# Unmasked attention: the value products of two steps together, at the beginning of every second step

### Which function is being tuned?

```
# q, k, v: (4 batches, 16 heads, 1024 rows, 8 wide), q and k rotated
scores = einsum('bhqd,bhkd->bhqk', q, k) / sqrt(8)
attn = softmax(scores, axis=-1)
ao = einsum('bhqk,bhkd->bhqd', attn, v)
```

### What was edited?

Before, TensorE runs the value products of step n-1 at the end of step n. Now it runs none in even steps; at the beginning of each odd step from 3 on it runs those of steps n-3 and n-2, ahead of the step's scores. ScalarE copies the output bank of a finished half at the start of step 1 of the next half, not after step 0. The last two products stand after the loop. Buffers stay as they are.

```diff
@@ TensorE
             for n in range(STEPS):
+                if n % 2 == 1 and n > 2:
+                    values(n - 3)
+                    values(n - 2)
                 if n % NT == 0:
                     pe.wait_ge(max_in, 16 * GH * (n // NT + 1))
                 scores(n, 0)
@@
                     turn_max(n // NT + 1)
-                if n > 0:
-                    values(n - 1)
+            values(STEPS - 2)
             values(STEPS - 1)
             turn_raw(HALVES - 1)
@@ ScalarE
             for n in range(STEPS):
+                if n % NT == 1 and n > NT:
+                    take_raw(n // NT - 1)
                 if n >= NP:
                     act.wait_ge(pv_done, n - NP + 1)
@@
-                if n % NT == 0 and n > 0:
-                    take_raw(n // NT - 1)
```

### Where does the old version spend its time?

How to read it: one execution, slowest core, us unless ns; L and a number is a source line. 1 busy time by engine, 2 the same in 40 slices (tenths; PEclk the granted TensorE clock), 3 DMA queues, 4 the chain that set the end, 5 groups by cost and what they waited for, 6 DMA issues and landing times. The chain is left out here.

```text
span 2314.4 us, 35514 instructions
## 1 busy us (share of the span) xinstructions
PE 2049.4 (89%) x12848; PEld 1177.8 (51%) x12848; DVE 1574.2 (68%) x3062; ACT 1249.4 (54%) x2370; POOL 570.2 (25%) x589
## 2 busy tenths in 40 slices
PE   5759999999999984746999999999999699999997
PEld 3335555555555543522333333333333289999997
DVE  3457888888888863756888888888888234444443
ACT  2314555555555551112777777777777546555664
POOL 0005777778778782121000000000000000000000
PEclk9758999999999996865999999999999889999999
DMA  6752222322322103561110011000100100000000
GB/s 190 227 154 61 64 51 65 70 51 58 77 51 52 47 15 125 219 235 47 36 35 24 24 31 39 24 24 27 44 24 1 53 10 15 15 15 15 15 10 14
DMA packets 62826, 136.23 MB, mean 59 GB/s; under 512 B 12825, under 2 KB 30593, under 8 KB 62145
## 3 DMA queue, kind: packets, MB, share of 16 engines
q1 hardware_dynamic: 62656, 134.03, 19.4%
HBM read 78.89 MB, written 54.53 MB: 58 GB/s over the span
## 5 line engine op out<-in xcount | busy, mean ns | idle before, releaser
L1229 DVE TENSOR_REDUCE f_part_max<-f_ps_m 128x2 f32<-128x1024 f32 x512 | 602.3, 1220 | 147.3 <-PE f_ps_m L1117 144.8
L1209 ACT ACTIVATE f_probs<-f_ps_s 128x512 f32<-128x512 f32 x1024 | 529.0, 605 | 182.2 <-PE f_ps_s L1146 182.2
L865 ACT ACTIVATE a_probs<-a_ps_s 128x512 f32<-128x512 f32 (+3 forms) x768 | 351.8, 491 | 357.2 <-PE a_ps_s L741 252.0
L886 DVE TENSOR_REDUCE a_part_max<-a_ps_w 128x1 f32<-128x512 f32 (+3 forms) x768 | 385.3, 550 | 96.5 <-PE a_ps_w L688 74.8
L592 POOL TENSOR_TENSOR a_sums<-a_sums,a_probs 128x512 f32<-128x512 f32 (+3 forms) x384 | 376.4, 1009 | 15.3 <-ACT a_probs L865 13.7
L1146 PE MATMUL f_ps_s<-f_q,f_k 64*128 64x512 f32 x1024 | 353.2, 472 | 10.4 <-ACT f_probs L1209 6.2
L1146 PEld LDWEIGHTS f_ps_s<-f_q,f_k 64*128 64x128 f32 x1024 | 142.0, 185 | 337.1 <-ACT f_probs L1209 257.7
L739 PE MATMUL a_ps_s<-a_many,a_one 97*128 97x512 f32 (+3 forms) x768 | 302.9, 415 | 8.1 <-DMA a_many<-a_rows 3.2
L686 PE MATMUL a_ps_w<-a_one,a_many 96*128 96x512 f32 (+3 forms) x768 | 283.9, 412 | 27.7 <-DMA a_one<-k1h 20.8
L1159 PE MATMUL f_ps_o<-f_probs,f_v 128*32 128x512 f32 x2048 | 273.3, 606 | 0.0
L2046 PE MATMUL e_ps_y<-e_w,e_hid 128*128 128x128 f32 x2048 | 239.4, 275 | 0.0
(11 more groups left out here) (183 smaller groups left out, 2044.8 us busy)
## 6 DMA issues: line engine op xcount, KB each, us to landing
a_many<-q1h SPq DMA_DIRECT2D x32, 512.0 KB, 6.6
q1h<-q_hi SPq DMA_DIRECT2D x16, 512.0 KB, 2.7
q1l<-q_lo SPq DMA_DIRECT2D x16, 512.0 KB, 3.7
a_many<-q1l SPq DMA_DIRECT2D x16, 512.0 KB, 8.6
y<-a_y SPq DMA_DIRECT2D x32, 256.0 KB, 2.0
m_y<-y SPq DMA_DIRECT2D x4, 2048.0 KB, 7.9
v<-m_v_ext SPq DMA_DIRECT2D x4, 2048.0 KB, 8.2
f_v<-v SPq DMA_DIRECT2D x16, 512.0 KB, 3.2
```

The source lines that it names most:

```text
L865: nc.scalar.activation(probs[:, k % NP, j, lo:HALF], ps_s[:, (GH * k + j) % NS, lo:HALF], ACT.Exp, scale=scale).then_inc(exp_done, 1)
L886: dve.reduce_max(part_max[:, i, j, kk:kk + 1], ps_w[:, bank, 0:width], AX.X).then_inc(work_free, 1)
L1209: nc.scalar.activation(probs[:, n % NP, j, :], ps_s[:, m % NS, :], ACT.Exp, scale=scale).then_inc(exp_done, 1)
L1229: dve.reduce_max(part_max[:, h % 2, i, 2 * pair:2 * pair + 2, kk], ps_m[:, place["max", u] % NW, :, :], AX.X).then_inc(max_taken, 1)
```

### How fast was the old version?

| | value |
|---|---|
| median of the runs | 2310.68 us |
| the profiled execution, its own time | 2316.17 us |
| its span in the profile | 2314.4 us |
| TensorE busy | 2049.4 us (89%) |
| VectorE busy | 1574.2 us (68%) |
| ScalarE busy | 1249.4 us (54%) |
| exponentials of this attention (L1209) | 1024, 605 ns each |
| its max reductions (L1229) | 512, 1220 ns each |

### Did it help?

Slower: a run takes 2.5% more time than it did.

The changed kernel takes 2372.03 us (median of 6 runs, 2365.08 to 2378.22), the kernel before 2313.76 us in the same comparison (2307.89 to 2318.22). The ratio is 1.0252, with a 95% interval of 1.0226 to 1.0278: 58.3 us slower.

The account below looks back on a forecast made before the run. It took the unmasked attention to be bound by a loop through TensorE and ScalarE, not by summed work: 24.9 us a half against 23.2, +54 us in full, taken as +43, giving 2354 us, range 2318 to 2380.

Parts of the forecast that it names:

- That little is saved: Unmasked attention: no work removed, only the values' wait on ScalarE (33.1 us in 492) and one switch per two steps.
- That an odd step becomes a long loop and an even step cannot make up for it: Unmasked attention, scores 3 to scores 3: odd step 3.56 us, even at least 2.07; 5.63 a pair against 5.40.
- The 2.07: Even step of the unmasked attention: time in us of ScalarE's four exponentials, below which the step cannot go.
- That VectorE makes it worse: Unmasked attention: VectorE starts late in odd steps, the even step's second max unit waits; pair near 5.9 us.
- The sum over a half (eight steps): Unmasked attention: 23.7 us plus some 0.9 and 0.3 for turns, 24.9 against 23.2; in full +54 us.
- the turns of the sums and of the maxima: Added to each half of the unmasked attention: some 0.9 us for the sums, 0.3 for the maxima.
- The 23.2: Present time in us of a half (eight steps) of the unmasked attention, from 743 us in 32 halves.
- The discount from 54 to 43 us: Whole kernel: the full loss of +54 us taken as +43, since steps may even out a little.
- The way to a faster kernel, turns that hide in the even steps: Unmasked attention: VectorE queueing free, 1 us turns hidden; 22.9 us per half, about 2301 us; faster 0.11.

### Why was the prediction right, and which steps of it were off?

The forecast was slower, 2354 us in a range of 2318 to 2380. The kernel before took 2313.8 us in the comparison and the changed one 2372.0: 58.3 us slower. The cause is the grouping of two steps' value products: with the same products one step at a time, but as late as in the change, the kernel took 2315.2 us. Two products in a row hold the next scores back until ScalarE has nothing left to do (1.57 us of idling in two plain steps, 1.20 before), and the new order also brings TensorE's clock down in some places.

- **That little is saved: right.** The change was said to remove only a wait of the values for ScalarE and one switch between kinds of product in two steps. Of the wait, 33.1 us in 492, 20.6 us stayed. Two products hold the next scores for 1.86 us where one holds them for 1.00, so the switch saved is 0.14 us in a pair. The Trainium skill, "TensorEngine Tiling (Array Packing)", section "Key Properties", says that a change of tiling mode drains the engine; the 0.14 us agree with a cost of that kind, and show how small it is here.
- **That an odd step becomes a long loop and an even step cannot make up for it: right, the even step put too long.** The forecast was 3.56 us from a step's last scores to the next step's last in the odd step and at least 2.07 in the even one, 5.63 for the pair. ScalarE has three score banks; while TensorE is in two value products it runs dry, and in the next step it can go no faster than its four exponentials. With VectorE's reductions halved, so that they hold nothing up in plain steps, the two took 3.52 and 1.96 us. The 2.07 counted the whole of the last exponential, whose end overlaps the next one's start; eight in a row took 4.03 us. The pair took 5.49 us, against 5.34 before (the forecast had 5.40).
- **That VectorE makes it worse: right, and near its size.** VectorE was to bring the pair from 5.63 to about 5.9 us, 0.27 us more; it brought it from 5.49 to 5.72, 0.23 us more. The second max unit of the even step waits for a slot. The two scores behind it then start together, and the values follow 0.33 us later, instead of 0.43 us after last scores that go alone. With the halved reductions the loss fell from 58.3 to 31.5 us; part of that 27 us is the clock, below.
- **The sum over a half (eight steps): too high, and set against a wrong base.** It was forecast as 24.9 us against 23.2. Measured, at full clock, are 24.45 against 23.40. Four pairs took 22.9 us where 23.7 was forecast; the turns of the sums and of the maxima added 1.10 and 0.48 us where 0.9 and 0.3 were put, for which no row was named. The 23.2 came from dividing the length of the whole stage by 32, and its last half, with the max units used up, is short; the exponentials of a middle half give 23.40. So the order costs 1.05 us a half, 30 us in the 29 middle halves, and not the 1.7 us of the forecast, 54 us in all.
- **What the prediction did not have: TensorE's clock.** It went from 1.00 throughout to eight stretches at 0.50 (1.2 GHz) in the middle, 1.6 us each in the length of a half, and six at the end. Each in the middle begins 0.4 to 0.9 us after the start of a gap of 0.48 us, in which TensorE waits for VectorE to free a slot for the turn of the sums. Two matmuls without use in each such gap brought the kernel from 2372.0 to 2351.2 us, with the clock at 1.00 through the middle. So 20.8 us of the 58.3 are the clock; the other 37.5 are the order and the low clock that stayed at the end of the stage (10.2 us of it). The Trainium skill, "TensorE: Matmul & The Clock Gate", section "A second HAM failure mode: psum-queue depth-cycling", tells of a kernel in which short stalls between groups of matmuls make the clock swing between its two levels; this trace agrees, with gaps of 0.2 to 0.5 us.
- **The discount from 54 to 43 us, since "steps may even out a little", had no row behind it.** The order alone did cost less than the sum said, for the reasons above; the clock more than gave it back. That the full sum lay near 58 us is luck: two errors offset each other.
- **The way to a faster kernel, turns that hide in the even steps: did not come.** A pair with the turn of the sums took 6.82 us, 1.10 above a plain pair, where the turn cost 1.03 us in a step before: it still waits for VectorE, 0.49 us now and 0.41 then. The turn of the maxima did come down, from 1.00 to 0.48 us. The 22.9 us forecast for this case exceed four pairs of 5.63 by 0.4 us, for which no row was named.

The last two halves took 13.0 us more than before, 56.7 against 43.7, with 23.9 us of low clock in them. No run separates order and clock there. With the clock lower for 10.2 us only, they took 51.2 us, 0.39 us less for each microsecond of low clock; in the middle 27.3 us of it cost 13 us, 0.48 each. By these two rates the clock is 9 to 11 of the 13.0 us, an estimate.

### What carries over to other kernels?

Where a consumer lives on few buffers (three banks here), a producer's other work should come in pieces no longer than the buffered work lasts. Grouping pieces to save switches starves the consumer once in a group, and the steps without them cannot run faster than the consumer does. Before grouping, compare the switch saved (0.14 us in two steps) with what the consumer idles more (0.37 us in two steps, 1.57 instead of 1.20). And when a reordering gives a busy TensorE a new half-microsecond wait in each round, look at the granted clock after it, not only at the waits.

### What did the runs show of the hardware that was not expected?

TensorE's clock fell although the engine's matmuls covered 93% of the middle of the stage (619.98 of 670 us, against 642.17 before, where it never fell). How much idle time there is in all does not decide it. Busy time by stretch of the kernel before, the changed one, the changed one with 256 score products made twice in the even steps, and the changed one with 62 matmuls more in the gaps ahead of the turns of the sums (start and end, length, busy us of TensorE first and with its count; the granted clock is the third number from the end):

```profile
1110.00:1780.00 670.00, 642.17 (x3895) 238.38 (x3887) 557.25 (x545) 502.39 (x973) 0.00 (x0) 1.00 0.09 28
...
1110.00:1780.00 670.00, 619.98 (x3654) 244.03 (x3650) 516.64 (x511) 470.31 (x914) 0.00 (x0) 0.98 0.09 29
...
1110.00:1780.00 670.00, 633.67 (x3799) 267.88 (x3792) 514.38 (x501) 466.29 (x898) 0.00 (x0) 0.98 0.10 28
...
1110.00:1780.00 670.00, 632.88 (x3792) 257.09 (x3793) 528.37 (x524) 480.44 (x934) 0.00 (x0) 1.00 0.10 28
```

The last two leave TensorE about the same idle time, 36.3 and 37.1 us. In the third the gap ahead of the turn of the sums had grown to 0.70 us and the clock fell ten times in the middle halves (nine of them in this window); in the fourth that gap was filled and it did not fall at all. So it matters where the idle time lies. The kernel before has idle time ahead of its turns of the sums too, and kept its clock:

```profile
1417.29 0.63 PE L1135 MATMUL f_ps_m<-ident,f_raw 128*128 128x128 f32 x4 [0.41 <-DVE f_part_max L1229]
```

And the changed kernel lost it in only eight of its 29 middle halves, though each has the gap. So the gap alone does not decide, and what else counts with it stays open. What a low stretch costs is plain: value products of 3.04 instead of 1.92 us, and 1.6 us in the half.
